# Routing of a mixture of experts: router matrix stationary, logits in four column groups, token rows in a ring of five half groups

## The edit

The seven tables are loaded by `moe_layer`, ahead of the expert weights and `norm_stats`, not at the start of `route`. The logits are formed with the router matrix (padded with zeros to 32 columns) as stationary and 512 tokens as moving operand, four products in four groups of 32 columns of the array; the result, 8 of 32 rows per product in use, is copied to SBUF and transposed back by four transposes. The rows lie in a ring of five half groups with a semaphore each; `norm(1)` stands ahead of `group(0)`; the second half's copy of x stands behind the exponential; `sidx` has three buffers.

```diff
@@ -870,47 +870,42 @@
-def route(nc, g, dram, tag, slots, dst, s_fill):
-    U = GROUP
+def route(nc, g, dram, tag, slots, dst, s_fill, k, s_k):
+    U, Q, RING = GROUP, 4, 5
     NG = NT // U
+    HB = U // 2
     with ExitStack() as stack:
         m = Mem(nc, stack, tag)
-        Wr = m.sb("Wr", [P, DC, E])
-        tri = m.sb("tri", [P, P], BF16)
-        oneb = m.sb("oneb", [P, P], BF16)
-        jrow = m.sb("jrow", [P, 1, E])
-        reset = m.sb("reset", [P, E * U])
-        trash = m.sb("trash", [P, 1])
         ntrash1 = m.sb("ntrash1", [P, 1])
-        left = m.sb("left", [P, NT])
         r1, mb = m.sb("r1", [P, NT]), m.sb("mb", [P, NT])
-        rows = m.sb("rows", [P, 2 * U, ROW])
-        xT = [m.sb(f"xT{j}", [P, HALF]) for j in range(U // 2)]
+        rows = m.sb("rows", [P, RING * HB, ROW])
+        xT = [m.sb(f"xT{j}", [P, HALF]) for j in range(Q * DC)]
+        lT = m.sb("lT", [P, HALF])
         d, ex, cnd, posm = (m.sb(n, [P, U, E]) for n in ("d", "ex", "cnd", "posm"))
         ohb = m.sb("ohb", [P, U, E], BF16)
         tot, pre = m.sb("tot", [P, E, U]), m.sb("pre", [P, E, U])
         mx, mn, idx, ssum, pos1, slot = (m.sb(n, [P, U]) for n in ("mx", "mn", "idx", "ssum", "pos1", "slot"))
-        sidx = [m.sb(f"sidx{j}", [P, U], U32) for j in range(2)]
+        sidx = [m.sb(f"sidx{j}", [P, U], U32) for j in range(3)]
         psT = [m.ps(f"psT{j}") for j in range(4)]
-        psL = [m.ps(f"psL{j}") for j in range(2)]
+        psL, psS = m.ps("psL"), m.ps("psS")
         psC = [m.ps(f"psC{j}") for j in range(2)]
         fixed = lambda n: m.sem(n, moved=True)
-        s_w, s_xn, s_tp, s_xT, s_lp, s_lg, s_dv = (fixed(n) for n in ("s_w", "s_xn", "s_tp", "s_xT", "s_lp", "s_lg", "s_dv"))
-        s_ex, s_oh, s_cum, s_row, s_xc, s_base, s_bs = (fixed(n) for n in ("s_ex", "s_oh", "s_cum", "s_row", "s_xc", "s_base", "s_bs"))
-        s_sc = [fixed(f"s_sc{j}") for j in range(2)]
-        loads = [(Wr[:, :, :], dram["Wr"].rearrange("(c p) e -> p c e", p=P)), (tri[:, :], dram["tri"].bitcast(BF16)),
-                 (oneb[:, :], dram["oneb"].bitcast(BF16)), (jrow[:, 0, :], dram["jrow"]),
-                 (reset[:, :], dram["reset"]), (trash[:, :], dram["trash"]), (left[:, :], dram["left"])]
-        W = 16 * len(loads)
+        s_xn, s_tp, s_xT, s_lp, s_lT, s_ls, s_lg, s_dv = (fixed(n) for n in ("s_xn", "s_tp", "s_xT", "s_lp", "s_lT", "s_ls", "s_lg", "s_dv"))
+        s_ex, s_oh, s_cum, s_row, s_xc, s_base, s_bs, s_one = (
+            fixed(n) for n in ("s_ex", "s_oh", "s_cum", "s_row", "s_xc", "s_base", "s_bs", "s_one"))
+        s_sc = [fixed(f"s_sc{j}") for j in range(RING)]
+        tile_at = lambda n, i: (2 * n + i // HB) % RING * HB + i % HB
+        half_at = lambda n, q: slice(tile_at(n, q * HB), tile_at(n, q * HB) + HB)
+        scattered = lambda h: (s_sc[h % RING], 16 * HB * (h // RING + 1))
         m.start()
         with nc.Block() as block:
             @block.sync
             def _(sp):
-                for out, src in loads:
-                    sp.dma_start(out, src).then_inc(s_w, 16)
                 for b in range(B):
                     sp.wait_ge(s_base, TB * (b + 1))
                     sp.dma_start(dst[S * b:S * b + S, :].rearrange("(i p) d -> p i d", p=P),
@@ -919,60 +914,63 @@
             @block.tensor
             def _(pe):
-                def score(n, jp):
-                    if n >= 2 and jp == 0:
-                        pe.wait_ge(s_lg, n - 1)
-                    pe.wait_ge(s_xT, n * (U // 2) + jp + 1)
-                    for j in (2 * jp, 2 * jp + 1):
+                pe.wait_ge(s_k, k.loaded)
+                for n in range(NG):
+                    for j in range(Q):
+                        pe.wait_ge(s_xn, n * U + 4 * j + 4)
                         for c in range(DC):
-                            last = nc.tensor.matmul(psL[n % 2][:, j * E:(j + 1) * E], xT[jp][:, (j % 2) * D + c * P:(j % 2) * D + (c + 1) * P],
-                                                    Wr[:, c, :], start=(c == 0), stop=(c == DC - 1))
-                    return last
-                pe.wait_ge(s_w, W)
-                for n in range(NG):
-                    par = n % 2
-                    for jp in range(U // 2):
-                        k = n * (U // 2) + jp
-                        pe.wait_ge(s_xn, n * U + 2 * jp + 2)
-                        if k >= 4:
-                            pe.wait_ge(s_xT, k - 3)
-                        for jj in range(2):
-                            for c in range(DC):
-                                last = nc.tensor.transpose(psT[k % 4][:, jj * D + c * P:jj * D + (c + 1) * P],
-                                                           rows[:, par * U + 2 * jp + jj, c * P:(c + 1) * P], g.ident[:, :])
-                        last.then_inc(s_tp, 1)
-                        if jp:
-                            score(n, jp - 1)
-                    score(n, U // 2 - 1).then_inc(s_lp, 1)
+                            w = n * Q * DC + j * DC + c
+                            if w >= 4:
+                                pe.wait_ge(s_xT, w - 3)
+                            for t in range(4):
+                                last = nc.tensor.transpose(psT[w % 4][:, t * P:(t + 1) * P],
+                                                           rows[:, tile_at(n, j + 4 * t), c * P:(c + 1) * P], g.ident[:, :])
+                            last.then_inc(s_tp, 1)
+                    if n:
+                        pe.wait_ge(s_lT, n)
+                    pe.wait_ge(s_xT, (n + 1) * Q * DC)
+                    for c in range(DC):
+                        for j in range(Q):
+                            last = nc.tensor.matmul(psL[32 * j:32 * (j + 1), :], k.Wr[:, c, :], xT[j * DC + c][:, :],
+                                                    start=(c == 0), stop=(c == DC - 1), skip_group_check=True)
+                    last.then_inc(s_lp, 1)
+                    pe.wait_ge(s_lT, n + 1)
+                    if n:
+                        pe.wait_ge(s_lg, n)
+                    for t in range(4):
+                        last = nc.tensor.transpose(psS[:, t * P:(t + 1) * P], lT[:, t * P:(t + 1) * P], g.ident[:, :])
+                    last.then_inc(s_ls, 1)
                     pe.wait_ge(s_oh, n + 1)
                     flat = ohb[:, :, :].rearrange("p i e -> p (i e)")
-                    nc.tensor.matmul(psC[par][:, 0:U * E], tri[:, :], flat, start=True, stop=True)
-                    nc.tensor.matmul(psC[par][:, U * E:2 * U * E], oneb[:, :], flat, start=True, stop=True).then_inc(s_cum, 1)
+                    nc.tensor.matmul(psC[n % 2][:, 0:U * E], k.tri[:, :], flat, start=True, stop=True)
+                    nc.tensor.matmul(psC[n % 2][:, U * E:2 * U * E], k.oneb[:, :], flat, start=True, stop=True).then_inc(s_cum, 1)
             @block.scalar
             def _(a):
-                a.wait_ge(s_w, W)
-                a.wait_ge(s_dv, 3)
+                def copy_x(n, q):
+                    if 2 * n + q >= RING:
+                        a.wait_ge(*scattered(2 * n + q - RING))
+                    a.activation(rows[:, half_at(n, q), 2 * D + 1], k.left[:, n * U + q * HB:n * U + (q + 1) * HB], ACT.Copy)
+                    a.activation(rows[:, half_at(n, q), D:2 * D], g.xres[:, n * U + q * HB:n * U + (q + 1) * HB, :],
+                                 ACT.Copy).then_inc(s_xc, 1)
+                a.wait_ge(s_k, k.loaded)
+                a.wait_ge(s_one, 2)
                 for n in range(NG):
-                    par = n % 2
-                    half = U // 2
-                    if n >= 2:
-                        a.wait_ge(s_sc[par], 16 * U * (n // 2))
-                    a.activation(rows[:, par * U:(par + 1) * U, 2 * D + 1], left[:, n * U:(n + 1) * U], ACT.Copy)
-                    for q in range(2):
-                        i, r = n * U + q * half, par * U + q * half
-                        ins = a.activation(rows[:, r:r + half, D:2 * D], g.xres[:, i:i + half, :], ACT.Copy)
-                        ins.then_inc(s_xc, 1)
-                        for jp in range(q * half // 2, (q + 1) * half // 2):
-                            k = n * half + jp
-                            a.wait_ge(s_tp, k + 1)
-                            if n:
-                                a.wait_ge(s_lp, n)
-                            a.activation(xT[jp][:, :], psT[k % 4][:, :], ACT.Copy).then_inc(s_xT, 1)
+                    copy_x(n, 0)
+                    for w in range(n * Q * DC, (n + 1) * Q * DC):
+                        a.wait_ge(s_tp, w + 1)
+                        if n:
+                            a.wait_ge(s_lp, n)
+                        a.activation(xT[w % (Q * DC)][:, :], psT[w % 4][:, :], ACT.Copy).then_inc(s_xT, 1)
+                    a.wait_ge(s_lp, n + 1)
+                    if n:
+                        a.wait_ge(s_ls, n)
+                    a.activation(lT[:, :], psL[:, :], ACT.Copy).then_inc(s_lT, 1)
                     a.wait_ge(s_lg, n + 1)
```

(84 more changed lines are left out.)

## The program it belongs to

```python
def _L0_ffn_ref(x, Wr, W1, W2):            # N_EXPERTS, DMODEL, DFF = 8, 256, 1024
    cap = int(CAP_FACTOR * B * S / E)       # 1280
    t = x.reshape(-1, D)
    probs = jax.nn.softmax(t @ Wr, axis=-1)
    idx = jnp.argmax(probs, axis=-1)
    pmax = jnp.max(probs, axis=-1)
    onehot = jax.nn.one_hot(idx, E, dtype=jnp.int32)
    pos = jnp.sum(jnp.cumsum(onehot, axis=0) * onehot, axis=-1) - 1
    kept = pos < cap
    flat = idx * cap + jnp.minimum(pos, cap - 1)
    disp = jnp.zeros((E * cap, D), t.dtype).at[flat].add(t * kept[:, None].astype(t.dtype))
    ein = disp.reshape(E, cap, D)
    h = jax.nn.relu(jnp.einsum('ecd,edf->ecf', ein, W1))
    eout = jnp.einsum('ecf,efd->ecd', h, W2).reshape(E * cap, D)
    comb = jnp.where(kept[:, None], eout[flat], t)
    factor = jnp.where(kept, pmax, jnp.ones_like(pmax))
    return (comb * factor[:, None]).reshape(B, S, D)
...
x = x + _L0_ffn_ref(_layernorm(x, axis=-1), Wr, W1, W2)   # twice, as layers 2 and 4
```

## Where the time went without the edit

| what | value |
|---|---|
| median of three runs | 3552.92 us (3546.84 to 3554.93) |
| the profiled execution: its own time, its span | 3550.38 us, 3548.6 us |
| busy share: TensorE, VectorE, ScalarE, GpSimd | 82%, 50%, 49%, 45% |
| one indirect store of 128 rows on GpSimd: busy, idle to the next | 0.96 us, 0.30 us |
| the same, from issue to landing, median | 3.8 us |
| GpSimd's wait for `sidx`, layer f1, three waits | 35.8 us |
| seven table loads of f2: first and last issue on SyncE's queue | at 2791.94 us, 2795.40 us |
| base tiles of a group on ScalarE (line 979, 16 of them) | 7.96 us |
| copy of half a group of x on ScalarE (line 966) | 1.90 us |
| four transposes into one bank (line 942) | 1.09 us |
| copy of that bank to SBUF (line 973) | 0.60 us |
| a product of 128x512 f32 in another layer (line 398): busy per instruction, 503.0 us / 1024 | 0.49 us |

### One profiled run, no edit

One profiled execution on the slowest core, in us unless ns is written; L12 is line 12 of the kernel. 1 busy time (PEld: TensorE's weight loads), 2 busy tenths in 40 slices (PEclk: granted clock), 3 DMA queues, 4 the chain that ended last, 5 costly groups with the idle time before them and its releaser, 6 DMA issues. The chain is left out here.

```text
span 3548.6 us, 49299 instructions
## 1 busy us (share of the span) xinstructions
PE 2908.4 (82%) x16692; PEld 2161.5 (61%) x16692; DVE 1780.5 (50%) x2682; ACT 1726.7 (49%) x3829; POOL 1597.7 (45%) x1408
## 2 busy tenths in 40 slices
PE   4888888888765599999957788788778566999998
PEld 2444444444445588888835555555556555888887
DVE  7999999999953011111126665666666420111110
ACT  5888888888735211111126555755676441111111
POOL 4888988898734211111116544553556142111111
PEclk7999999999975699999978888888888657999999
DMA  4662222222225411221024233413432253122110
GB/s 148 173 185 81 72 68 73 73 69 72 72 73 184 163 69 68 85 106 68 15 81 144 76 101 113 140 54 109 132 92 92 85 179 136 70 89 101 68 68 17
DMA packets 162081, 343.20 MB, mean 97 GB/s; under 512 B 16711, under 2 KB 110346, under 8 KB 153632
## 3 DMA queue, kind: packets, MB, share of 16 engines
q1 hardware_dynamic: 142656, 289.04, 24.7%
q0 software_dynamic: 17920, 50.50, 4.0%
q10 hardware_dynamic: 1248, 0.31, 0.0%
HBM read 228.87 MB, written 115.12 MB: 97 GB/s over the span
## 5 line engine op out<-in xcount | busy, mean ns | idle before, releaser
L660 POOL TENSOR_TENSOR ssm_hh<-ssm_hh,ssm_crep 128x1024 f32<-128x1024 f32 x256 | 605.1, 2366 | 123.8 <-DVE ssm_hh L821 119.2
L821 DVE TENSOR_TENSOR_SCAN ssm_hh<-ssm_Ad,ssm_slot 128x1024 f32<-128x1024 f32 x256 | 584.3, 2282 | 20.6 <-DVE ssm_slot L815 0.5
L398 PE MATMUL ssm_yps<-ssm_hh,ssm_diag 128*128 128x512 f32 x1024 | 503.0, 596 | 12.4 <-POOL ssm_hh L660 12.3
L388 PEld LDWEIGHTS ssm_slot<-g_ident,ssm_vT 128*128 128x128 f32 x2048 | 231.4, 142 | 291.9 <-DVE ssm_hh L821 144.8
L534 ACT ACTIVATE ssm_vT<-ssm_xn,ssm_BT 128x256 f32<-128x256 f32 x960 | 407.6, 495 | 0.0
L388 PE MATMUL ssm_slot<-g_ident,ssm_vT 128*128 128x128 f32 x2048 | 299.0, 280 | 90.6 <-DVE ssm_hh L821 58.6
L524 ACT ACTIVATE ssm_Ad<-ssm_delta,ssm_negA 128x1024 f32<-128x1024 f32 x256 | 293.7, 1147 | 136.6 <-DVE ssm_hh L821 128.3
L1875 POOL TENSOR_TENSOR gla_Fr<-gla_Fr,gla_later 128x512 f32<-128x512 f32 x256 | 324.0, 1297 | 66.6 <-DMA gla_Fr<-gla_frow 66.6
L1172 ACT ACTIVATE f1e_h<-f1e_psH 128x512 f32<-128x512 f32 x160 | 95.5, 597 | 495.5 <-PE f1e_psH L1140 495.5
L1172 ACT ACTIVATE f2e_h<-f2e_psH 128x512 f32<-128x512 f32 x160 | 95.5, 597 | 493.7 <-PE f2e_psH L1140 493.7
L815 DVE SCALAR_TENSOR_TENSOR ssm_slot<-ssm_Ad,ssm_slot 128x1024 f32<-128x1024 f32 x256 | 309.7, 1210 | 25.4 <-PE ssm_slot L388 21.1
(11 more groups left out here) (320 smaller groups left out, 4713.3 us busy)
## 6 DMA issues: line engine op xcount, KB each, us to landing
ssm_crep<-ssm_crows SPq DMA_DIRECT2D x128, 512.0 KB, 3.7
gla_Fr<-gla_frow SPq DMA_DIRECT2D x64, 1024.0 KB, 4.6
slots<-g_zero SPq DMA_DIRECT2D x54, 771.0 KB, 7.2
f1e_rows<-slots SPq DMA_DIRECT2D x40, 514.0 KB, 10.2
f2e_rows<-slots SPq DMA_DIRECT2D x40, 514.0 KB, 10.3
f1w<-in_W SPq DMA_DIRECT2D x16, 1024.0 KB, 7.7
f2w<-in_W SPq DMA_DIRECT2D x16, 1024.0 KB, 8.1
g_xres<-in_x SPq DMA_DIRECT2D x8, 1024.0 KB, 11.8
```

Of the source, the lines that this page charges most:

```text
L388: last = nc.tensor.transpose(slot[t % 2][:, q * P:(q + 1) * P], vT[N % 2][:, q, c * P:(c + 1) * P], g.ident[:, :])
L398: last = nc.tensor.matmul(yps[:, c, h * HALF:(h + 1) * HALF], diag[:, k, :], hh[t % RING][:, h * HALF:(h + 1) * HALF], start=(n == 0), sto ...
L660: p_.tensor_tensor(hh[t % RING][:, :], hh[t % RING][:, :], crep[N % 3][:, :], ALU.mult).then_inc(s_hc, 1)
L821: v.tensor_tensor_scan(hh[t % RING][:, :], Ad[t % 3][:, :], slot[t % 2][:, :], 0.0, ALU.mult, ALU.add).then_inc(s_h, 1)
```

## On the chip

The kernel now needs 2.3% less time.

The changed kernel took 3464.62 us (median of four runs, 3463.87 to 3473.43) against 3549.88 us for the kernel before, a ratio of 0.9769 (95% interval 0.9754 to 0.9783). The medians lie 85 us apart; by the ratio it is some 82 us. A second comparison of the same two kernels gave 3463.75 against 3549.13 us, again 85 us by the medians, at a ratio of 0.9747 (0.9728 to 0.9766). The profiled execution took 3473.43 us and is the longest of its four; its span is 3471.6 us, 77.0 us shorter than the profiled one before.

A forecast was written before the change was run, and what follows sets the result against it. Each routing sits on the path, paced by GpSimd's 64 stores and its waits for slots. Gains of about 5, about 9 and 20 to 26 us make 34 to 40 us per layer, about 70 us in all: 3483 us, between 3464 and 3508.

The forecast's parts named there:

- the tables would give 5 us a layer: Before the routing: loading tables earlier removes VectorE's 9.9 us wait, costs about 3.8 us of SyncE loads; net about 5 us.
- the first group would give 9 us: From first norm to slots, 31 us: norm moves into TensorE's time, logits take some 17 us, not 21; gain about 9 us.
- GpSimd's waits come from the norm that holds the next slots back: Between groups: 37.2 us in three waits, as VectorE's norm before the next slots waits for the whole previous group to land.
- these waits would fall from 12 to about 4 us each: Between groups: the norm waits for only half a group, so GpSimd waits about 4 us, not 12; gain 20 to 26 us.
- ScalarE's round might become the pace at 24 us: Between groups: ScalarE's round of 24 us, against 20 us of stores, may set the pace, with gaps of 4 to 6 us.
- The slow case: New logits chain stretches ScalarE's round to about 45 us a group; 33 us lost against 14 gained per layer, 3591 us; slower 0.02.
- nothing outside the two routings changes: Whole kernel: the sum held only routing terms, 34 to 40 us per layer over two layers, none for other stages.
- eight times 0.5 us: First group's logits on TensorE: eight wide products of at most 0.5 us each, within some 17 us for the logits.

## Review

### Why the prediction was right on the total, and where it was not

The main cause of the measured gain is the new form of the logits, and with it the ring: with the router matrix stationary, a group's logits come so early that GpSimd's third wait nearly closes and that the fifth half group can be used. With the logits of before put back into the changed kernel it took 3526.4 us, 62 us of the gain gone, though the ring, the early tables and the early norm were in it. With the ring cut to four half groups it took 3486.8 us, 22 us gone; its routings were still 42.6 us shorter than before, out of 65.6 us. The tables and the early norm were not taken out alone; what they gave is read from the rows.

The total is right by a narrow margin and in part by luck: 70 us less were forecast and 85 us measured, of which the routings gave 66 us in the profiles. 3464.62 us is just above the low end of 3464 us.

- That the tables would give 5 us a layer: 9.1 us of wait less, 3.9 us of later statistics, net 5.2 us. Right, though the forecast's own 9.9 and 3.8 us make 6.1 us: some idle time stayed, 1.3 us at the barrier ahead of the norm.
- That the first group would give 9 us: 8.2 us in layer f2, from 31.8 to 23.6 us between the first norm and the first store. Right in size, in part by luck. The logits came 17.6 us after the norm's start, as the forecast's 17 us said, but the terms named for them (transposes, products, a copy, four transposes) add up to some 14.5 us. What was left out is that ScalarE starts only 5.6 us after the first norm does, since it waits for two small tables that VectorE now works out behind that norm; and the wide products took 3.6 us, at the granted clock of 0.5.
- That GpSimd's waits come from the norm that holds the next slots back: this holds for two of the three. Behind the third, 9.7 and 9.8 us before, stood no norm; it ended on the logits. With the ring and the logits of before all three were some 11 to 12 us, with the ring of four and the new logits the third was 1.4 and 2.9 us. So the ring, credited with this term, needed the new logits.
- That these waits would fall from 12 to about 4 us each, perhaps to 4 to 6: this term was mis-sized. The two waits on a landing were 7.7 and 8.3 us in f2, 6.7 and 6.7 in f1. The forecast's 4 us leave some 3 us for the landing, which is what the old norm saw after the issue of the last store, but half a group lands while ScalarE's fresh base tiles are on their way to DRAM: 7.6 us. With the base stores held back (one execution) the landing took 3.1 us and the waits 3.3 and 3.9 us. The gain between groups was 18.4 us in f2 and 21.0 us in f1, where 20 to 26 us were forecast.
- That ScalarE's round might become the pace at 24 us: in f2 the last round was 22.8 us, paced so; the first two were 27.6 and 28.3 us, paced by the landing. The slow case, a round of 45 us, did not come.
- That nothing outside the two routings changes, as the sum has no term for it: this step failed. The two routings gave 65.6 us in the profiles, a little under the 70 forecast, and the measured time is at the low end of the range because more was gained elsewhere. The attention stage, unchanged, took 902 us in both profiles of the changed kernel and 914 us in both of the kernel before. At one line of its loop TensorE's products stood idle for 9.2 us in five passes, not 22.5, and 64 idle products put into the kernel before brought that down too (8.9 us), with the stage at 903.8 us; but the timed runs of that kernel did not get faster by a measurable amount (0.9995, 0.9981 to 1.0009). And the stage varies without this wait: 892.3 us with the ring of four, 902 us with five. What took the timed gain beyond the 66 us of the routings to 85 us stays open, as do the conditions under which that wait appears.

Before the old logits were put back I credited the ring and the early norm separately and expected some 24 us of waits a layer. They were 35 us: a round of 31.7 us, bound by ScalarE and TensorE, stood right behind the landing, and my estimate of 29 us for it left out that ScalarE's second copy of x was now part of it.

### What to carry to other kernels

Two chains can bind a loop at nearly the same length, here 33 us through the landing and 31.7 us through the logits; making the landing shorter alone closed almost none of the waits, making the logits shorter alone only the one that did not stand behind a landing. So measure the second with the first taken away, before crediting either. A wait moved to an earlier transfer meets other traffic than the old one did: price it from what runs at that time. And when a change moves more than its stage, compare the borders of every stage in both traces, with a second profile of each kernel, and see where the profiled execution lies among the timed ones.

### What the runs showed of the hardware

Four products in four column groups run beside each other. The changed kernel's windows over the wide products of the first and the second group, TensorE's busy time, weight loads and granted clock among the columns:

```profile
core 0: us, PE busy (x) PEld busy (x) DVE busy (x) ACT busy (x) POOL busy (x), PEclk, DMA share, GB/s
2762.80:2766.40 3.60, 3.58 (x16) 0.59 (x16) 0.00 (x0) 0.00 (x0) 0.00 (x0) 0.50 0.00 0
2785.40:2787.40 2.00, 1.92 (x16) 0.50 (x16) 0.00 (x0) 0.00 (x0) 1.70 (x2) 1.00 1.03 362
```

The eight products are sixteen instructions, two for each. They took 1.92 us at full clock (2.4 GHz), 0.12 us each, where full-width ones of another layer take 0.49 us at a granted clock of 0.98; at 1.2 GHz, granted in the first, third and fourth group, they took 3.6 us. TensorE had paused for ScalarE's copies ahead of all four. The forecast had eight times 0.5 us, close to the 3.6 us by luck: it took an instruction's time for a whole product's, had the products run one after the other, and took the full clock. The Trainium skill, TensorEngine Tiling (Array Packing), section Tiling Modes, says that different tiles can load weights and multiply in parallel; this trace agrees. The last two columns show the other surprise: indirect stores and base stores together keep the DMA engines full, at 362 GB/s, and there the landing took 7.6 us. With the base stores held back the engines were 0.54 busy, at 211 GB/s, and it took 3.1 us.

Code that isn't touched can change its time: TensorE's idle time before the products of one line of the attention loop went from 22.5 to 8.9 us, in five passes, with 64 products added ahead of it that compute nothing. The Trainium skill, Runtime: NRT & Kernel Launch, section Instruction fetch mechanics, says that instructions are fetched in blocks of 16 KiB and that a taken branch can force a fetch before work goes on. The profile agrees on the size (instruction queue: 152 packets, 2.49 MB, 16.4 KB each); that such a fetch is what TensorE waits for at this line, no run here shows.
